# A six-block decoder: one product for B and C, score products in pairs, query stacks in pieces, second banks for two tiles, a new order with 299 unread products

### Which function is being tuned?

```python
# block 1: state-space scan over l, one group, 4 heads of 64
xn = _rmsnorm(x, norm_w); proj = einsum('bld,pd->blp', xn, in_proj_w)   # z, x_ssm, B, C, dt
dt = softplus(dt_raw + dt_bias); dA = exp(-exp(A_log) * dt); dtx = dt[..., None] * xh
h = h * dA_t + dtx_t[..., None] * B_t[:, :, None, :]
y_t = einsum('bhpn,bhn->bhp', h, C_t)
# block 2: attention with one head and a mask; block 3: 8 experts that each choose their 32 rows of 128
# block 4: linear attention, 16 heads
# block 5: attention over ctx, 16 heads
scores = einsum('bhqd,bhkd->bhqk', q, k) / sqrt(8)
attn = softmax(scores); out = einsum('bhqk,bhkd->bhqd', attn, v)
# block 6: 6 experts with a top-2 gate
h = gelu(einsum('bsd,edh->ebsh', x, W1) + b1); y = einsum('ebsh,ehd->ebsd', h, W2) + b2
out = einsum('ebsd,bse->bsd', y, combine)
x = _layernorm(x + out)
```

### What was edited?

- B and C: the product of their two weight matrices is made once, in tile 0 (w_gram, kept in SBUF by a copy on ScalarE); a tile then takes one wide product with it (m_bc), and m_gram multiplies by the transposed rows themselves.
- Score products for the exponentials: a step x_weights now makes eight products, in alternating row halves into both banks of the lane, where two steps made four each; it waits for two exponentials of the step before.
- The query stack is read from DRAM in three parts, each with its own semaphore, where it was read once after all three had been written.
- Tile 7 alternates its two expert products of block 6 between two banks each; tile 0 alternates the first expert product of block 3 between two banks.
- The order strings of all engines are new. The unread products go from 95 h and 154 m (249) to 98 h and 201 m (299); in the last two tenths of TensorE's string they go from 63 to 92.

```diff
@@ -116,44 +116,43 @@
 
 TURNS = {
     "pe": (
-        "0000hh0hh000hh01hhh1000hhh00000hhh020112100hhh0hhh0110hhhh0101hhhhhhhh10hh010hhhhhhhh0111110hhhhh0100110"
...
-        "5676755mmmmm7mm757676756755555556mmmmmmm755767m67555555mmm55555675557mm77657mm767577757mm75755776m77655m"
-        "mm5576m765655677655675755765755576675566766566m66mmm66666666mmm66666666mmm66666667mmm767mmm7mmm7mmm7mmm7"
-        "mmm7mmmmm76mm677mm777777mmmmm7767777677776677777777mmm77777777766766mm66767mm76766mmm7767766777677766777"
-        "677767767"
+        "0mmmmmmm000hh0h00hh0hhh0hhhhhhh2hhhh00h00100010h02hhhh011hh1h110hhh0hh0110hhhhhhhhh0110hh0111h110hh0h011"
...
+        "44646m6446mm4mm4445644646564465456mm65665657657776576776567765556557575557555775677655775557555755565765"
+        "7576mmmm675mm5655767655mm565655757mm7557mmm5mm55576557656775576567mm76777676767mm77677666mm666mmmm766766"
+        "mmmm667766676667666676676mm6mm677mm7mmmmmmm6mm6m66mmmmmmmmmmmmmmm66mm66mm676767m6667m67676m767676mm667mm"
+        "m6777777mmmm777777mmmm777777mmmm7777777mm7mm7mmmmmmmmmmmmmmmm7mm7m777hhhhhhh7hhhhh77777777777777777"
     ),
...
@@ -210,6 +211,17 @@
 
+        def up_bank(i, g, n):
+
+            return 3 if number(i, g) == tiles - 1 and n % 2 else 0
+
+        def down_bank(i, g, e):
+            return 2 if number(i, g) == tiles - 1 and e % 2 == 0 else 1
+
+        def choice_bank(i, g, e):
+
+            return 2 if number(i, g) == 0 and e % 2 else 0
+
         def ahead(i, g):
...
@@ -376,12 +389,13 @@
 
+            q_slots = {"h": slice(0, 3), "m": slice(3, 5), "l": slice(5, 6)}
+
             def q_to_dram(part):
-                slots = {"h": slice(0, 3), "m": slice(3, 5), "l": slice(5, 6)}[part]
 
...
                     sp.wait_ge(*at(i, g, f"x_q_{part}"))
-                    to_slots(q_parts[g][slots], PARTS["hml".index(part)][g]).then_inc(q_out[g], 16)
+                    to_slots(q_parts[g][q_slots[part]], PARTS["hml".index(part)][g]).then_inc(q_out[part][g], 16)
                 return step
...
@@ -407,13 +421,17 @@
 
-            def stack_q(i, g):
-                stacks_read(i, g)
-                sp.wait_ge(q_out[g], i * 48 + 48)
-                qd = q_parts[g].rearrange("s (d j r) n -> (s d) j r n", d=HD, j=2)
-                for j in range(2):
-                    sp.dma_start(stacks(i, g)[0][64 * j:64 * j + KROWS], qd[:, j])\
-                        .then_inc(stack_in[number(i, g) % SETS], 16)
+            def stack_q(part):
+
+                def step(i, g):
+                    stacks_read(i, g)
+                    sp.wait_ge(q_out[part][g], i * 16 + 16)
+                    qd = q_parts[g][q_slots[part]].rearrange("s (d j r) n -> (s d) j r n", d=HD, j=2)
+                    start = HD * q_slots[part].start
+                    for j in range(2):
+                        sp.dma_start(stacks(i, g)[0][64 * j + start:64 * j + start + qd.shape[0]], qd[:, j])\
+                            .then_inc(stack_in[number(i, g) % SETS], 16)
+                return step
 
...
@@ -438,8 +456,8 @@
             run(sp, "sp", [
-                load_ctx_rows, k_to_dram, stack_k, q_to_dram("h"), q_to_dram("m"), q_to_dram("l"), stack_q,
-                stack_shift, load_next, store,
+                load_ctx_rows, k_to_dram, stack_k, q_to_dram("h"), q_to_dram("m"), stack_q("h"), q_to_dram("l"),
+                stack_q("m"), stack_q("l"), stack_shift, load_next, store,
             ])
...
@@ -451,12 +469,12 @@
             dense = wt["shapes"][:, 0:W // 2].bitcast(BF16)
-            shared = {}
-
-            def filler(k, last_read):
-                def step(i, g):
-                    if k in shared:
-                        pe.wait_ge(*at(*shared[k], last_read))
+            last_read = {}
+
+            def filler(k):
+                def step(i, g):
+                    if k in last_read:
+                        pe.wait_ge(*last_read[k])
                     mm(bank[0][k][:], dense[:, 0:P], dense, start=True, stop=True)
...
@@ -486,21 +504,23 @@
                 t = flat(T[g])
+                if number(i, g) == 0:
+                    mm(bank[g][0][:, 0:P], wt["bc"][:, 1, :], wt["bc"][:, 0, :], start=True, stop=True)\
+                        .then_inc(gram_weight, 1)
                 wide(g, 1, wt["inT"][:, 256:384], t, "m_xs0")
-                wide(g, 0, wt["inT"][:, 512:640], t, "m_b")
 
...
                     pe.wait_ge(*at(*ahead(i, g), "m_skip11"))
-                shared[3] = i, g
+                last_read[3] = at(i, g, "m_skip11")
                 wide(g, 3, wt["inT"][:, 384:512], flat(T[g]), "m_xs1")
 
-            def m_c(i, g):
-                pe.wait_ge(*at(i, g, "m_b_sb"))
-                wide(g, 0, wt["inT"][:, 640:768], flat(T[g]), "m_c")
+            def m_bc(i, g):
+                pe.wait_ge(gram_weight_sb, 1)
+                wide(g, 0, w_gram[:], flat(T[g]), "m_bc")
 
             def m_dtt(i, g):
-                pe.wait_ge(*at(i, g, "m_c_sb"))
+                pe.wait_ge(*at(i, g, "m_bc_sb"))
                 gates(g, 0, wt["dtT"][:], "m_dtt")
...
@@ -509,10 +529,10 @@
             def m_gram(i, g):
-                pe.wait_ge(*at(i, g, "m_c_sb"))
+                pe.wait_ge(*at(i, g, "m_bc_sb"))
                 pe.wait_ge(*at(i, g, "m_tap03"))
                 for b in range(GB):
-                    last = mm(bank[g][1][:, b * P:(b + 1) * P], A[0][g][:, b, :], A[1][g][:, b, :],
+                    last = mm(bank[g][1][:, b * P:(b + 1) * P], T[g][:, b, :], A[1][g][:, b, :],
                               start=True, stop=True)
...
@@ -660,10 +680,14 @@
                         pe.wait_ge(*at(i, g, "f_xi_sb1"))
-                    else:
+                    elif number(i, g):
                         pe.wait_ge(counted["f_act"][g], nth(i, g, "f_act", e - 1))
+                    elif e >= 2:
+                        pe.wait_ge(counted["f_act"][g], nth(i, g, "f_act", e - 2))
+                    if choice_bank(i, g, e) == 2:
+                        last_read[2] = counted["f_act"][g], nth(i, g, "f_act", e)
                     for f in range(FT0):
-                        last = mm(bank[g][0][:, f * P:(f + 1) * P], wt["w1"][:, e, f * P:(f + 1) * P],
+                        last = mm(bank[g][choice_bank(i, g, e)][:, f * P:(f + 1) * P], wt["w1"][:, e, f * P:(f + 1) * P],
                                   A[6 + e // 4][g][:, e % 4, :], start=True, stop=True)
...
@@ -766,12 +790,12 @@
                     if n == 0:
-                        pe.wait_ge(stack_in[number(i, g) % SETS], 64 * (number(i, g) // SETS) + 64)
+                        pe.wait_ge(stack_in[number(i, g) % SETS], 128 * (number(i, g) // SETS) + 128)
                         pe.wait_ge(*at(i, g, "x_v_sb"))
...
                             pe.wait_ge(*at(*ahead(i, g), "x_sum3"))
-                        shared[2] = i, g
+                        last_read[2] = at(i, g, "x_sum3")
                     if n >= 1:
...
@@ -792,19 +816,20 @@
 
-                b, s, j = n // 4, n % 4 // 2, n % 2
-                rows = slice(64 * j, 64 * j + SROWS)
+                b, s = n // 2, n % 2
 
...
                         pe.wait_ge(*at(i, g, "x_nm_l"))
-                    if n >= 2:
-                        pe.wait_ge(counted["x_p"][g], nth(i, g, "x_p", n - 2))
+                    else:
+                        pe.wait_ge(counted["x_p"][g], nth(i, g, "x_p", 2 * n - 1))
                     q_set, k_set = stacks(i, g)
                     for m in range(4):
-                        last = mm(bank[g][n % 2][:, m * P:(m + 1) * P], k_set[rows, 4 * s + m, b * P:(b + 1) * P],
-                                  q_set[rows, 4 * s + m, b * P:(b + 1) * P], start=True, stop=True)
+                        for j in range(2):
+                            rows = slice(64 * j, 64 * j + SROWS)
+                            last = mm(bank[g][j][:, m * P:(m + 1) * P], k_set[rows, 4 * s + m, b * P:(b + 1) * P],
+                                      q_set[rows, 4 * s + m, b * P:(b + 1) * P], start=True, stop=True)
                     last.then_inc(counted["x_b"][g], 1)
...
@@ -869,41 +894,44 @@
                         pe.wait_ge(*at(i, g, "e_gt_sb"))
+                    elif number(i, g) < tiles - 1:
+                        pe.wait_ge(counted["e_act"][g], nth(i, g, "e_act", n - 1))
+                    elif n >= 2:
+                        pe.wait_ge(counted["e_act"][g], nth(i, g, "e_act", n - 2))
+                    mm(bank[g][up_bank(i, g, n)][:], wt["we1"][:, e, f * P:(f + 1) * P],
+                       flat(T[g]), start=True, stop=True).then_inc(counted["e_up"][g], 1)
+                return step
+
+            def e_down(e):
+                def step(i, g):
+                    pe.wait_ge(counted["e_act"][g], nth(i, g, "e_act", FT1 * e + FT1 - 1))
+                    if number(i, g) < tiles - 1 and e:
+                        pe.wait_ge(counted["e_acc"][g], nth(i, g, "e_acc", e - 1))
+                    elif e >= 2:
```

(90 more changed lines are left out.)

16 lines of the change are left out of this document (3 added, 13 removed), and 1 row of the table SEQUENCES.

### What did one profiled run look like?

The page is one execution under the profiler, slowest core; times in us unless marked ns, Lnnn a source line. Parts: engine busy times, 40 slices in busy tenths (PEclk is TensorE's granted clock), DMA queues, the critical chain, the costliest instruction groups (busy, mean ns, idle before and its releaser), DMA issues.

```text
span 937.0 us, 20807 instructions
## 1 busy us (share of the span) xinstructions
PE 862.4 (92%) x8161; PEld 569.5 (61%) x8161; DVE 614.4 (66%) x2022; ACT 527.6 (56%) x942; POOL 219.0 (23%) x305
## 2 busy tenths in 40 slices
PE   5898999999998999999989999999998999998996
PEld 2446747677664556756766557656675576743565
DVE  5766586674868854687855776666787656654334
ACT  3453644555676598767385544856355546653552
POOL 2333243113122003331042204231045131100000
PEclk9999999999999999999999999999999999998799
DMA  9200113032032001032002400040202111220000
GB/s 318 91 1 13 35 42 73 3 91 70 1 93 81 11 1 35 3 80 67 3 3 69 103 11 3 2 111 4 68 14 60 23 35 35 69 69 14 1 1 23
DMA packets 23277, 42.88 MB, mean 46 GB/s; under 512 B 2814, under 2 KB 16652, under 8 KB 21388
## 3 DMA queue, kind: packets, MB, share of 16 engines
q1 hardware_dynamic: 23180, 41.55, 16.0%
HBM read 26.60 MB, written 14.68 MB: 44 GB/s over the span
## 4 chain that ended last, share of the span: by engine, by line
PE 57%; DVE 18%; ACT 12%; issue 10%; POOL 3%; DMA 0%; POOLq 0%; DVEq 0%; ACTq 0%
PE bank L874 8%; PE bank L887 8%; PE bank L666 6%; PE bank L685 5%; PE bank L473 4%; PE bank_heads L820 3%; PE bank L468 3%; PE bank L609 3%; PE bank L806 2%; DVE st L928 2%; DVE sm L921 2%; PE bank L697 2%; PE bank_mamba L473 2%; POOL sm L1596 1%; ACT PT L1533 1%
## 5 line engine op out<-in xcount | busy, mean ns | idle before, releaser
L1596 POOL TENSOR_TENSOR sm<-sm,neg_half 128x4 f32<-128x4 f32 x56 | 59.9, 1069 | 539.0 <-DVE sm L942 520.2
L1554 ACT ACTIVATE HF<-bank,w_columns 128x512 f32<-128x512 f32 x96 | 65.6, 686 | 80.3 <-PE bank L874 79.8
L874 PE MATMUL bank<-T,w_we 128*128 128x512 f32 x192 | 103.2, 624 | 5.3 <-ACT HF L1554 5.1
L887 PEld LDWEIGHTS bank<-w_we,HF 128*128 128x128 f32 x768 | 91.7, 192 | 16.1 <-issue 15.4
L887 PE MATMUL bank<-w_we,HF 128*128 128x128 f32 x768 | 94.1, 276 | 0.2 <-DVE R L1365 0.2
L1533 ACT ACTIVATE PT<-bank 128x512 f32<-128x512 f32 x128 | 74.1, 596 | 28.2 <-PE bank L806 25.5
L921 DVE TENSOR_REDUCE sm<-bank 128x4 f32<-128x512 f32 (+1 forms) x104 | 64.9, 644 | 34.5 <-PE bank_heads L781 15.5
L1365 DVE SCALAR_TENSOR_TENSOR R<-bank,sm,R 128x128 f32<-128x128 f32 x192 | 53.9, 342 | 42.7 <-PE bank L887 42.7
L1615 POOL TENSOR_SCALAR PT<-w_shapes,sm 128x128 f32<-128x128 f32 x128 | 53.4, 436 | 99.6 <-DVE sm L1060 73.3
L666 PE MATMUL bank<-A,w_w 128*128 128x128 f32 x512 | 72.3, 284 | 4.7 <-ACT HT L1489 2.4
L666 PEld LDWEIGHTS bank<-A,w_w 128*128 128x128 f32 x512 | 62.4, 191 | 19.2 <-ACT HT L1489 9.1
(11 more groups left out here) (224 smaller groups left out, 1788.1 us busy)
## 6 DMA issues: line engine op xcount, KB each, us to landing
KS<-k_parts SPq DMA_DIRECT2D x16, 384.0 KB, 6.3
QS<-q_parts SPq DMA_DIRECT2D x16, 384.0 KB, 5.3
w_w<-in_w_w SPq DMA_DIRECT2D x2, 2048.0 KB, 12.1
k_parts<-PT SPq DMA_DIRECT2D x16, 256.0 KB, 2.9
q_parts<-HT SPq DMA_DIRECT2D x8, 384.0 KB, 2.6
A<-in_x SPq DMA_DIRECT2D x8, 256.0 KB, 3.0
CT<-in_ctxT SPq DMA_DIRECT2D x8, 256.0 KB
A<-in_ctx SPq DMA_DIRECT2D x8, 256.0 KB, 3.4
```

The source lines that it names most:

```text
L874: mm(bank[g][0][:], wt["we1"][:, e, f * P:(f + 1) * P], flat(T[g]), start=True, stop=True).then_inc(counted["e_up"][g], 1)
L887: last = mm(bank[g][1][:, b * P:(b + 1) * P], HF[e % 2][g][:, f, b * P:(b + 1) * P], wt["we2"][:, e, f, :], start=(f == 0), stop=(f == FT1 ...
L1554: act.activation(HFW[g][:, 2 * (e % 2) + f, :], bank[g][0][:], ACT.Gelu, bias=col["b1"][:, n:n + 1]).then_inc(counted["e_act"][g], 1)
L1596: pool.tensor_tensor(sm[6][g][:, first:first + GB], sm[7][g][:, 0:GB], neg_half[:], ALU.pow)\
```

### How long did it take before?

| | |
|---|---|
| time, median of 3 runs | 931.42 us (930.39 to 931.48) |
| profiled execution, its time | 938.78 us |
| span of its profile | 937.0 us |
| TensorE products (PE) busy | 862.4 us (92%), 8161 instructions |
| TensorE weight loads (PEld) busy | 569.5 us (61%) |
| VectorE (DVE) busy | 614.4 us (66%) |
| ScalarE (ACT) busy | 527.6 us (56%) |
| GpSimd (POOL) busy | 219.0 us (23%) |
| granted TensorE clock, mean | 0.985 of full |

### What happened to the run time?

Change in run time: -3.4%.

| | before | after |
|---|---|---|
| time, median | 931.45 us (930.39 to 933.82) | 902.85 us (900.64 to 906.24) |
| ratio, 95% interval | | 0.9655 (0.9599 to 0.9711) |
| span of the profile (its execution's time) | 937.0 us (938.78) | 904.4 us (906.24) |
| TensorE products busy | 862.4 us | 831.1 us |
| weight loads recorded | 8161 | 8197 |

The change makes the kernel 28.6 us faster by the medians. The kernel before takes 930 to 934 us in most executions and 938 to 942 us at a lower granted clock (0.979 to 0.985, against 0.991 to 0.998) in about two of five, and the ratio counts all of them, so it shows more gain than the medians do. Both profiles are of executions longer than their medians, the one before by 7.3 us, with the clock at 0.74 over 40 us near its end, and the one after by 3.4 us, so of the 32.6 us between the two spans about 4 are not part of the medians' gain.

A forecast was written before the change was run, and what follows sets the result against it. The prediction took TensorE to bound the kernel, busy 862.4 of 937 us. Its terms, -8 - 8 + 5 - 2 - 2 - 1 - 2 = -18, gave 913 us; it stated 914 us, range 902 to 929.

The forecast's parts named there:

- TensorE bounds the kernel: Whole kernel: TensorE busy 862.4 of 937 us, room only at the two ends; a product removed mid-kernel saves nearly its duration.
- taking the score products in alternating row halves: Score products for the exponentials: 512 busy 49.7 us against 41.1 for the maxima's, so pairing gives about 8 us.
- one wide product a tile less: Wide float32 products: two a tile become one, 1.06 us each, 8.5 less 0.3 for the weights' product, about 8 us.
- the second banks give 2 us: First and last tile: removes ScalarE and VectorE waits that other tiles mostly fill, 2 us gained.
- query stacks in pieces: Query stack reads: pieces shorten a wait that other tiles cover, 1 us gained.
- 50 more unread products: TensorE: 0.29 us each, 29 in the last fifth of the order; cost 5 us, may return 2 us of low clock there.
- The case in which the 50 more lie in the way: Strongest opposing case: unread products cost 14.5 us, pairing returns nothing, order costs 5 us; ends at 943 us; slower, chance 0.08.
- the new order is worth 2 us: Order of steps: saves 2 us of the waits at the kernel's two ends.

### Why was the prediction wrong in size and right in direction?

**What caused the gain.** It is the new order together with the work that was removed and the second banks of tile 7. The order alone loses, the removed work alone gains nothing that can be told from zero, and the order with either the removed work, or the second banks and the stack in pieces, gains 9 to 10 us. With the new order, but the removed work put back, single banks and one read of the query stack, the kernel took 944.72 us, 11.5 us more than the kernel before beside it (933.21). Under that order, the removed work is worth 21.3 us (944.72 to 923.45), second banks and stack pieces 20.2 us (944.72 to 924.57), both 41.9 us, down to the 902.85 of the change. The work was put back as more products in the merged steps, so that an exponential waited for 22 products where it had waited for four in the kernel before; a part of the 21.3 us, and of the 11.5 us, may be this wait. Under the old order, removing the same work left 933.84 us where the kernel before had 934.25, ratio 0.9973 (0.9942 to 1.0003). What in the new order makes the freed time count isn't taken apart: it mixes the tiles' steps in another way on every engine, and it also has 18 table loads of 1.283 us less on ScalarE. The second banks in the old order were not run; in the trace before, TensorE's last 27 us have products of two tiles back to back, so there was little there for them to fill.

**In the forecast's terms.** It gave 16 us to the removed work, where the runs show 21.3 under the new order; 3 us to second banks and stack pieces, where they show 20.2; and a cost of 1 us to the order and the unread products together, where they show 11.5. The first two errors are 22 us and the last takes 10.5 of them back, which leaves 12, close to the 11 us between the forecast of 914 us and the measured 902.85. So the forecast came as near as it did because its errors pulled opposite ways. By the ratio (0.9655 of 931.45, 899 us) the time lies below the range of 902 to 929.

**That TensorE bounds the kernel, with 862.4 of 937 us busy, so that a product taken away in the middle is worth nearly its duration.** This is the step that failed. Merging the score products for the exponentials (one step of eight where there were two of four) and taking one product for B and C removed some 31 us of products in the old order too, and left the time where it was (933.84 against 934.25 us). Two things hid this in the 92%. About 70 us of it are the unread products; with them out of the changed kernel, the stretch from 200 to 800 us got no further at the same clock, so there they stand where TensorE would wait. And all engines work through fixed lists: with the merged steps in, TensorE came sooner to steps whose inputs weren't there, and its idle time before the score and value products grew from 6.8 to 19.6 us, mostly waiting for exponentials; the other waits that took up the rest weren't followed one by one. In the new lists the freed time turned into progress, and there the wide product put back into each tile cost 0.83 us a time. The Trainium skill says in Perfetto Trace Analysis, section Identifying the Most-Contended Engine, that the busy share of matmuls is no good measure of how near TensorE is to its limit. This case agrees, and the change without unread products shows one more reason: 794 us busy of 918, at a longer time.

**That taking the score products in alternating row halves gives about 8 us.** The term was mis-sized by three: the group lost 24.3 us of busy time, some 2 of them the low clock in the profile before. The 41.1 us it was compared with were the sum of two rows of one line whose products run at the same time; the line by itself is 25.4 us. The mechanism was also only half right. Alternation doesn't matter: with the eight products of a step made four and four the group was busy 26.6 us and the time 903.65 us. What counts is that the eight products of both halves stand together, 0.40 us, where four alone take 0.39. The Trainium skill, TensorE: Matmul & The Clock Gate, section The mechanism of its part on packing, has TensorE pull weight loads for other row groups ahead of products under way. That would fit an order within a step that makes no difference, as the 26.6 against 25.4 us show, but no run here tests it further.

**That one wide product a tile less gives about 8 us.** The wide products' busy time fell by 7.1 us, from 51.2 to 43.5 us with 0.6 given back for the product of the weights. Its worth was 6.7 us by putting it back under the new order, and nothing that shows under the old.

**That the second banks give 2 us, since other tiles fill these waits.** This term was mis-sized most of all. In the new order nothing else is left when tile 7 is in its last block, and single banks make that block 39.2 us long in place of 26.5. Some 7 us of the 39.2 run at a clock of 0.52, after the first wait.

**That query stacks in pieces give 1 us.** This was not measured by itself. Together with tile 0's second banks it is 2.8 us in the traces with the removed work out, and 7.8 us with it put back (the last block of tile 7 begins at 896.66 and 888.87 us).

**That 50 more unread products cost 5 us and return 2 us of the low clock.** The sign is doubtful. The forecast counts 29 of them in the last fifth of TensorE's string; they go from 63 to 104 there, 41 more. What the 50 are worth wasn't run, but all 299 return 17 us (919.87 us without them at a mean clock of 0.958), and so do the 249 in the old order (20 us, at 0.936). The case in which the 50 more lie in the way (+14.5 us) finds no support in these runs, though a run without unread products loses clock at the ends above all, and so can't say what they would cost there at a full one.

**That the new order is worth 2 us.** By itself it costs 11.5 us; its worth is that it makes the other parts count. A sum of separate terms had no place for that.

### What carries over to other kernels?

Where every engine follows a fixed list, the price of work depends on the list: some 31 us of TensorE work were worth next to nothing in the old one and 21 us in a new one, so in this kernel a change that removes work could be judged only after the lists were made anew, and the new list only with the work it was made for. A new list can also change the work itself: here it took 18 table loads, 23 us, from ScalarE. A busy share that holds unread products isn't a bound, and the sum of two rows whose products run at once isn't a price: subtract the first, and ask for the line alone before adding the second. When one tile finishes alone, look for a second bank there first: here it took 12.7 us from a last block of 39.2 us, where no other tile fills a wait.

### What did the runs show of the hardware?

Eight score products of 50x128 by 128 in bf16, four in each row half, take 0.40 us in one run of the list, and four of one half take 0.39 us between other work; the next product starts 0.32 us after the first in both. Whether the halves alternate changes the group by 1.2 us of 26, a part of it from a stretch at a low clock.

The granted clock fell where TensorE had gaps: with the unread products out it was 0.82 over the last 118 us. With single banks it was 0.52 over 7 us around the end of a wait of 3.76 us, and the two passes of a wide product took 2.07 us right after it, where they take 1.02 otherwise.

A table load on ScalarE took 1.283 us in every run, 85 of them in the old order and 67 in the new one, whatever else the kernel left out or put back.
